# 64-row causal attention: narrow score pieces packed into full bank pairs, small pieces moved inside a slot

**Profiler page.** How to read it: one execution, slowest core, us unless ns; L and a number is a source line. 1 busy time by engine, 2 the same in 40 slices (tenths; PEclk the granted TensorE clock), 3 DMA queues, 4 the chain that set the end, 5 groups by cost and what they waited for, 6 DMA issues and landing times.

```text
span 1369.8 us, 33524 instructions
## 1 busy us (share of the span) xinstructions
PE 1179.5 (86%) x11723; PEld 694.2 (51%) x11724; DVE 875.0 (64%) x1745; ACT 709.2 (52%) x1343; POOL 428.8 (31%) x397
## 2 busy tenths in 40 slices
PE   4768699999894836769999999999999999999997
PEld 4546567777563512246776444444444444444445
DVE  6745467787475887736666566666666666666633
ACT  4445366666442612535555555555555555555554
POOL 1067634444476027720000122222211222222220
PEclk9889899999997956989999999999999999999998
DMA  9522112111112001412221000000000000000002
GB/s 293 228 88 88 46 53 57 56 56 46 35 52 78 8 14 49 134 51 61 61 61 53 6 10 10 10 10 9 10 2 10 10 9 11 9 10 2 18 17 62
DMA packets 66260, 64.80 MB, mean 47 GB/s; under 512 B 11984, under 2 KB 57624, under 8 KB 66032
## 3 DMA queue, kind: packets, MB, share of 16 engines
q1 hardware_dynamic: 55632, 37.16, 9.2%
q0 software_dynamic: 10528, 26.23, 5.9%
HBM read 33.86 MB, written 29.23 MB: 46 GB/s over the span
## 4 chain that ended last, share of the span: by engine, by line
PE 60%; POOL 11%; issue 9%; DVE 8%; ACT 7%; DMA 2%; DVEq 1%; SPq 0%; ACTq 0%; POOLq 0%
PE PS L1213 17%; PE PS L1235 10%; POOL slots_in L343 10%; PE PS L507 10%; ACT arena L1339 6%; PE PS L1179 4%; PE PS L530 4%; PE PS L518 3%; PE PS L532 2%; PE PS L495 1%; DVE maxima L1412 1%; PE PS L1246 1%; PE PS L1219 1%; POOL arena L361 1%; DMA arena<-slots_out,slot 1%
## 5 line engine op out<-in xcount | busy, mean ns | idle before, releaser
L1412 DVE TENSOR_REDUCE maxima<-PS 128x2 f32<-128x1024 f32 (+3 forms) x384 | 366.0, 958 | 205.0 <-PE PS L1185 140.8
L1339 ACT ACTIVATE arena<-PS 128x1024 f32<-128x1024 f32 (+3 forms) x384 | 306.3, 811 | 271.4 <-PE PS L1219 164.1
L1213 PE MATMUL PS<-arena 64*128 64x512 f16 (+3 forms) x2304 | 254.6, 327 | 17.7 <-ACT arena L1339 11.1
L1504 POOL CAST arena<-arena 128x1024 f16<-128x1024 f32 x27 | 28.0, 1038 | 536.7 <-ACT arena L1327 536.7
L343 POOL DMA_INDIRECT slots_in<-XN,slot x128 | 136.8, 1069 | 148.4 <-DVE slot L867 100.3
L1213 PEld LDWEIGHTS PS<-arena 64*128 64x128 f16 x2304 | 85.0, 94 | 188.0 <-issue 96.4
L507 PE MATMUL PS<-weights,xeT 128*128 x852 | 164.9, 331 | 4.1 <-ACT xeT L655 0.6
L1235 PE MATMUL PS<-arena 128*32 128x512 f32 (+3 forms) x1536 | 163.9, 499 | 3.8 <-ACT arena L1339 3.7
L1179 PE MATMUL PS<-arena 64*128 64x512 f16 (+3 forms) x768 | 130.7, 338 | 39.1 <-DVE arena L1403 15.6
L1213 PE MATMUL PS<-arena,shift_unit 64*128 64x512 f16 (+3 forms) x768 | 125.9, 325 | 0.0
L530 PE MATMUL PS<-weights,arena 103*128 (+1 forms) x497 | 98.5, 274 | 8.2 <-DVE ye L961 7.1
(11 more groups left out here) (178 smaller groups left out, 1904.0 us busy)
## 6 DMA issues: line engine op xcount, KB each, us to landing
slots_in<-gat POOLq DMA_DIRECT2D x2, 4608.0 KB, 21.0
xe<-slots_in SPq DMA_DIRECT2D x142, 64.0 KB, 1.8
slots_out<-ye SPq DMA_DIRECT2D x142, 64.0 KB, 1.5
arena<-in_w_in SPq DMA_DIRECT2D x4, 816.0 KB
arena<-in_b_in SPq DMA_DIRECT2D x1, 3264.0 KB, 18.0
arena<-in_w SPq DMA_DIRECT2D x4, 704.0 KB
X<-in_x SPq DMA_DIRECT2D x4, 512.0 KB, 6.3
slots_in<-XN,slot POOLq DMA_INDIRECT x128
```

The costliest lines, as they stand in the source:

```text
L1213: mm = pe.matmul(PS[:, first + half, 0:width], left[rows, keys] if n < 3 else left[rows, :], right[rows, q % 2, c, m, queries], start=(n = ...
L1339: act.activation(prob1[:, x % 2, 2 * m:2 * m + 2, 0:width], banks[:, :, 0:width], ACT.Exp, scale=RANK ** -0.5).then_inc(exp1_done, 1)
L1412: dve.tensor_reduce(maxima1[:, q % 2, :, m, column], banks[:, :, 0:width], AX.X, ALU.max).then_inc(aux_free, 1)
```

**Starting point.**

| | before |
|---|---|
| median of 3 runs | 1369.3 us (1368.02 to 1370.43) |
| profiled execution: its own time, its span | 1371.56 us, 1369.8 us |
| TensorE (PE) busy over the span | 1179.5 us, 86% |
| VectorE (DVE) busy | 875.0 us, 64% |
| ScalarE (ACT) busy | 709.2 us, 52% |
| L1339 exponentials | 384 instructions, 306.3 us busy |
| L1412 block maxima | 384 instructions, 366.0 us busy |

**Reference program.**

```python
x = x + _L0_attn_ref(xn, ...) + _L0_ffn_ref(xn, ...)
xn = _layernorm(x, axis=-1)
x = x + _L1_attn_ref(xn, ...) + _L1_ffn_ref(xn, ...)

def _L1_attn_ref(hidden_states, basis_w, core, head_residual, v_w, v_b, o_w, o_b):
    latent = jnp.einsum('btc,rc->btr', hidden_states, basis_w)      # rank 64
    ...
    head_mats = core_sym[None] / float(H) + centered
    lt = jnp.einsum('btr,hrs->bhts', latent, head_mats)
    att = jnp.einsum('bhts,bus->bhtu', lt, latent) * (1.0 / math.sqrt(R))
    att = jnp.where(causal[None, None], att, jnp.float32(-jnp.inf))
    att = jax.nn.softmax(att, axis=-1)
    ...
    y = att @ v
    ...
    y = y @ o_w.T + o_b
```

**Modification.** Slots become 10 for each group. A slot now lists, for each use, its pieces (m, key tile, first column, width). In each chunk, the pieces of 384 and of 128 columns share a use, and the two of 256 columns (m = 0 and 1) form a slot with one use only. The same for the blocks, of which 384 stays alone, and pieces of 256, and of 128, are two to a use. The products themselves stay. A group has 18 score uses (24 before) and 20 block uses (24 before). The small uses go between a slot's values and its second score use, and some to another slot.

```diff
-        SLOTS = [(0, j, P * j, 512 - P * j) for j in range(4)] + [(1, j, max(512, P * j), min(512, SEQ - P * j)) for j in range(TB)]
+        def full(m, t):
+            return m, t, 0, 512
+
+        def score_slots(c):
+            own = 4 * c
+            return [(c, [[full(0, j)], [full(1, j)]]) for j in range(own + 1)] + \
+                   [(c, [[(m, own + 1, 0, 384), (m, own + 3, 384, 128)] for m in range(2)]),
+                    (c, [[(0, own + 2, 0, 256), (1, own + 2, 256, 256)]])]
+
+        def block_slots(c):
+            full_tiles = [3] if c == 0 else [7]
+            own = 4 * c
+            return [(c, [[full(0, i)], [full(1, i)]]) for i in full_tiles] + \
+                   [(c, [[(m, own + 2, 0, 384)] for m in range(2)]),
+                    (c, [[(m, own + 1 - n, 256 * m, 256 - 128 * n) for m in range(2)] for n in range(2)])]
+        SLOTS = score_slots(0) + score_slots(1)
+        BLOCKS = block_slots(0) + [(0, [[full(0, i)], [full(1, i)]]) for i in range(4, TB)] + block_slots(1)
         NS = len(SLOTS)
-        BLOCKS = [(3, 0), (2, 0), (1, 0), (0, 0), (4, 0), (5, 0), (6, 0), (7, 0), (7, 1), (6, 1), (5, 1), (4, 1)]
...
         def small_uses(q, x):
 
-            return ([("latent", q + 1, 1)] if x == 0 and q + 1 < NG else []) + \
-                   ([("shift", q, 1)] if x == 0 and q > 0 else []) + \
-                   ([("output", q - 1)] if x == 3 and q > 0 else []) + \
-                   ([("shift", q + 1, 0)] if x == 4 and q + 1 < NG else []) + \
+            return ([("shift", q, 1)] if x == 0 and q > 0 else []) + \
+                   ([("latent", q + 1, 1)] if x == 1 and q + 1 < NG else []) + \
+                   ([("output", q - 1)] if x == 2 and q > 0 else []) + \
+                   ([("shift", q + 1, 0)] if x == 3 and q + 1 < NG else []) + \
                    ([("latent", q + 2, 0)] if x == 7 and q + 2 < NG else [])
...
             def values(q, x):
...
-                for h in range(HG):
-
-                    v0 = ((b * TB + j) * HEADS + g * HG + h) * (HD + 1)
-                    mm = pe.matmul(PS[32 * h:32 * h + 32, 6 + c, lo - 512 * c:lo - 512 * c + width],
-                                   v_flat[:, v0:v0 + 32], prob1[:, x % 2, h, 0:width],
-                                   start=(j == 0), stop=(x in (3, NS - 1)), tile_position=(0, 32 * h))
+                tiles = [(j, at_col, width) for m, j, at_col, width in uses[0] if m == 0]
+                for j, at_col, width in tiles:
+                    for h in range(HG):
+
+                        v0 = ((b * TB + j) * HEADS + g * HG + h) * (HD + 1)
+                        mm = pe.matmul(PS[32 * h:32 * h + 32, 6 + c, 512 - width:512],
+                                       v_flat[:, v0:v0 + 32], prob1[:, x % 2, h, at_col:at_col + width],
+                                       start=(j == 0), stop=(x in (2, NS - 1)), tile_position=(0, 32 * h))
...
                         values(q, x - 1)
                     elif q > 1:
                         values(q - 1, NS - 1)
-                    scores(q, x, 1)
+                    for use in small_uses(q, x):
+                        small(use)
+                    if len(SLOTS[x][1]) == 2:
+                        scores(q, x, 1)
                     if q + 1 < NG:
                         block(q + 1, x, 1)
-                    for use in small_uses(q, x):
-                        small(use)
...
-                act.activation(prob1[:, x % 2, 2 * m:2 * m + 2, 0:width], banks[:, :, 0:width],
-                               ACT.Exp, scale=RANK ** -0.5).then_inc(exp1_done, 1)
+                if len(SLOTS[x][1]) == 2:
+                    act.activation(prob1[:, x % 2, 2 * n:2 * n + 2, :], banks, ACT.Exp, scale=RANK ** -0.5).then_inc(exp1_done, 1)
+                else:
+                    act.activation(prob1[:, x % 2, :, 0:256].rearrange("p (m a) t -> p m a t", m=2),
+                                   banks.rearrange("p a (m t) -> p m a t", m=2),
+                                   ACT.Exp, scale=RANK ** -0.5).then_inc(exp1_done, 1)
...
-                dve.tensor_reduce(maxima1[:, q % 2, :, m, column], banks[:, :, 0:width], AX.X, ALU.max).then_inc(aux_free, 1)
+                if len(pieces[n]) == 1:
+                    dve.tensor_reduce(maxima1[:, q % 2, :, m, column], banks[:, :, 0:width], AX.X, ALU.max).then_inc(aux_free, 1)
+                else:
+                    dve.tensor_reduce(maxima1[:, q % 2, :, :, column], banks.rearrange("p a (m t) -> p a m t", m=2)[:, :, :, 0:width],
+                                      AX.X, ALU.max).then_inc(aux_free, 1)
...
```

More of the change, by code:

```diff
@@ L1024, in two_layers @@
         NS = len(SLOTS)
-        BLOCKS = [(3, 0), (2, 0), (1, 0), (0, 0), (4, 0), (5, 0), (6, 0), (7, 0), (7, 1), (6, 1), (5, 1), (4, 1)]
-        PROLOGUE = ([("latent", 0, 0)] + [("block", 0, x, m) for x in range(4) for m in range(2)]
-                    + [("shift", 0, 0), ("latent", 0, 1)] + [("block", 0, x, m) for x in range(4, NS) for m in range(2)]
+        assert len(BLOCKS) == NS
+        PROLOGUE = ([("latent", 0, 0)] + [("block", 0, x, n) for x in range(3) for n in range(2)]
+                    + [("shift", 0, 0), ("latent", 0, 1)] + [("block", 0, x, n) for x in range(3, NS) for n in range(2)]
@@ L1041, in all_uses @@
                 for x in range(NS):
-                    for m in range(2):
-                        yield "score", q, x, m
+                    for n in range(2):
+                        if n < len(SLOTS[x][1]):
+                            yield "score", q, x, n
                         if q + 1 < NG:
-                            yield "block", q + 1, x, m
-                    yield from small_uses(q, x)
+                            yield "block", q + 1, x, n
+                        if n == 0:
+                            yield from small_uses(q, x)
             yield "output", NG - 1
@@ L1105, in two_layers @@
                 m = 2 * (q - 2) if q <= NG - 2 else 2 * (q - 1)
-                for step, x in enumerate(((1, 2, 3, 5), (8, 9, 10, 11))[i]):
+                for step, x in enumerate(((1, 2, 4, 5), (6, 7, 8, 9))[i]):
                     COMBINES[q, x] = (m + 2 * i, step // 2, step % 2)
@@ L1165, in latent_heads, with block @@
                 mm.then_inc(lt_made if pooled(use) else aux_full, 1)
-            def block(q, x, m):
-                use = ("block", q, x, m)
+            def block(q, x, n):
+                use = ("block", q, x, n)
                 wait_for_banks(use)
-                i, c = BLOCKS[x]
-                if x in (0, 4) and m == 0:
-                    wait_for_latent(q, i // 4, False)
+                c, pieces = BLOCKS[x]
+                if x in (0, 3) and n == 0:
+                    wait_for_latent(q, x // 3, False)
@@ L1173, in block @@
                 b, _ = group_of(q)
                 first, _ = banks_of(use)
-                width = min(512, (i + 1) * P - 512 * c)
-                own = (i + 1) * P - 512 * c <= 512
                 halves = [slice(64 * half, 64 * half + 64) for half in range(2)]
-                for half, rows in enumerate(halves):
-                    mm = pe.matmul(PS[:, first + half, 0:width], lt_hi[rows, q % 2, i // 4, m, (i % 4) * P:(i % 4 + 1) * P],
-                                   lat_hi[rows, b * SEQ + c * 512:b * SEQ + c * 512 + width], start=True, stop=not own)
@@ L1181, in block @@
[L1181 to L1186, removed]
+                for m, i, at_col, width in pieces[n]:
+                    own = i // 4 == c
+                    for half, rows in enumerate(halves):
+                        mm = pe.matmul(PS[:, first + half, at_col:at_col + width],
+                                       lt_hi[rows, q % 2, i // 4, m, (i % 4) * P:(i % 4 + 1) * P],
+                                       lat_hi[rows, b * SEQ + c * 512:b * SEQ + c * 512 + width], start=True, stop=not own)
+                    if own:
+                        for x2 in range(2):
+                            for half, rows in enumerate(halves):
+                                skip = 64 if half != x2 else 0
+                                mm = pe.matmul(PS[:, first + half, at_col + width - P + skip:at_col + width],
+                                               ident16[x2][rows, :], query_mask[x2][rows, skip:], start=False, stop=(x2 == 1))
@@ L1197, in turn_shift, with scores @@
                              identh[:]).then_inc(aux_full, 1)
-            def scores(q, x, m):
-                use = ("score", q, x, m)
+            def scores(q, x, n):
+                use = ("score", q, x, n)
                 wait_for_banks(use)
-                c, j, lo, width = SLOTS[x]
-                if x in (0, 4) and m == 0:
+                c, pieces = SLOTS[x]
+                if x in (0, 3) and n == 0:
                     wait_for_latent(q, c, True)
@@ L1207, in scores @@
                 first, _ = banks_of(use)
```

(70 more changed lines are left out.)

**Estimate beforehand.** TensorE was taken as the bound. Waits of some 2.5 us a group plus 0.4 of switching, less 0.3, left 2.6; over 14 groups 36 us, plus 2 for groups 0 and 15: 1369.3 - 38 = 1331 us, range 1319 to 1348.

**Outcome.** The edit saved 2.5% of the run time.

The kernel took 1335.22 us (median of 4 runs, 1333.55 to 1335.98), beside 1368.85 us for the kernel before; the ratio is 0.9751, 95% interval [0.9734, 0.9768], which is 33.6 us less. The profiled execution took 1334.5 us, with a span of 1332.7 us.

The account below looks back on a forecast made before the run.

Parts of the forecast that it names:

- TensorE bounds the stage, and only its waits and its switches between kinds of work can be won: Changed stage: TensorE busy 48.15 of 50 us, its products stay; only bank-pair waits and switches can be won.
- The 2 us forecast for the first and the last group: Groups 0 and 15, outside the 14 counted groups, may add 2 us of saving.
- The waits ahead of the narrow pieces close, with some saving on switches, about 1.8 us a group: Narrow slots' blocks: idle 0.28 and 0.34 us, about 1.2 us a group; 512-to-384-column step 0.2; switches 0.4.
- switches, forecast at 0.4 us: TensorE, per group: two values slots fewer save perhaps 0.4 us of switching between kinds of work.
- The moves end the 0.75 us wait after the shift and the 0.3 us wait behind latent and shift, since values cover the read: Scores after small uses: waits of about 0.75 and 0.3 us a group close, values before moved uses covering the read.
- New waits take 0.3 us a group back: Per group: new waits may take 0.3 us back, which leaves 2.6 us of saving.
- a late latent: Latent, a slot later, reaches its first user late: about 3 us a group, about 1375 us; slower overall had chance 0.06.

**Why the prediction came out right, and where its steps missed.**

The forecast was 1331 us (1319 to 1348); the kernel took 1335.2 us, 33.6 us less than before (ratio 0.9751 [0.9734, 0.9768]), and 38 us had been forecast. That the sum came so close is in part luck, for three of its terms missed in ways that partly cancel: in each group, packing brought 0.34 us more than forecast, moving the small pieces 0.17 us less, and the new waits took 0.35 us more. The main cause is the packing: with the small pieces of work put back in their old places, and only the narrow pieces packed, the kernel took 1335.4 us, 32.0 us less than the kernel before in the same session.

**TensorE bounds the stage, and only its waits and its switches between kinds of work can be won: right.** The matmuls stayed the same in number, TensorE was busy for 36.65 of 37.52 us in a group, and 14 groups became shorter by 33.4 us in the trace, most of them from 39.89 to 37.52 us. The 2 us forecast for the first and the last group are not settled: the traces show 2.2 us behind the 14 groups, and the time ahead of them varies by more than that between the runs, with the first output transposes at 760.6 to 767.2 us.

**The waits ahead of the narrow pieces close, with some saving on switches, about 1.8 us a group: right that they close, and somewhat small.** A narrow score use gave TensorE too little to do until ScalarE had read the bank pair of three places back (idle times of the weight loads of 0.28 and 0.34 us). With packing alone, these are gone from the chain, and a group is 2.14 us shorter. The forecast had counted the idle times of weight loads as TensorE's; time without any matmul fell by only 0.75 us a group, from 1.78 to 1.03 us, and the other 1.4 us came out of the busy time of the same matmuls, whose ends are modelled. How much of that is short waits and how much switches, forecast at 0.4 us, no run shows.

**The moves end the 0.75 us wait after the shift and the 0.3 us wait behind latent and shift, since values cover the read: wrong for the moves by themselves, and only in part right with packed slots.** With the moves alone the kernel took 1374.6 us, slower than before by a ratio of 1.0052 [1.0028, 1.0077]: second scores waited for the first exponential of their own slot, for the values in front of them, those of a piece of 128 columns, take only 0.36 us, and scores behind the output waited for VectorE. On packed slots the moves are worth 0.88 us a group (37.75 us with packing alone, 36.87 us with the moves and without the overlap below). There too, TensorE stands idle for 0.16 to 0.18 us ahead of second scores, until the exponential of first scores is done, twice in a group: the values of the slot with one use take 0.57 us, since both uses' heads share one key tile. The prediction had let values cover such reads.

**New waits take 0.3 us a group back: too small.** Of the two terms that made the sum come out high, this and the moves, it is the larger. The latent's new slot put GpSimd's subtraction (2.13 us) on top of VectorE's weighted sum of gathered rows, which took 2.21 us in place of 0.34 us; the maxima behind it came late, and TensorE waited for them. That cost 0.65 us in each of 13 groups, 8.4 us in the traces (the 14 periods take 521.3 us with the overlap, 512.9 us without it). With the sum one slot later the kernel took 1322.8 us (ratio 0.9663 [0.9621, 0.9705]), with the latent one slot earlier 1323.7 us (0.9681 [0.9639, 0.9723]), both with the sum at 0.34 us and groups of 36.87 us. These times are about 12 us below that of the whole change; what exceeds the 8.4 us lies outside the 14 periods or between the sessions, in which the kernel before itself differs by 1.5 us. So 2.14 us a group come from packing, 0.88 us from the moves, and 0.65 us go back to the overlap: 2.37 us. The prediction had named a late latent as its strongest way to a slower time, of about 3 us a group. The latent was not late for its user: no wait of TensorE in this stage of the trace is put down to GpSimd or a DMA. Its move did harm by another way, on an engine that was busy for two thirds of the time and off the bounding path.

The Trainium skill, "SBUF — State Buffer", section "SBUF: two separate sides", says that a VectorE operation with two inputs in SBUF and a GpSimd operation reading SBUF exclude each other from a shared port pair, the later one waiting for the whole of the other. The trace agrees: the sum, which started 0.07 us behind the subtraction, ended 0.15 us after it, while maxima read from PSUM took their usual 1.23 us beside the subtraction in the run with the sum one slot later.

**What to carry to other kernels.**

Where uses of very different length go through one short ring of buffers, cost each use against the read that it has to cover; packing short ones to full length can end waits with no work saved. Price a move of small pieces with the slots that it will meet, because the same move cost 0.36 us a group on unpacked slots and gave 0.88 us on packed ones. When a piece moves in time, list also what its followers on the other engines will now run beside.

**What the runs showed of the hardware.**

The operation held up by another engine shows in these profiles as a longer busy time and not as a wait: 2.21 us of "work" for a sum of 128x128 that takes 0.34 us. A group's largest duration against its median (2217 and 349 ns for the weighted sums after the change) finds it, while the list of waits names only its followers. VectorE's small scaling of maxima to f16 (L1454) looks alike: it took 0.41 us at 905.54 in the trace after, in place of 0.17 us, while GpSimd was issuing an indirect DMA from 905.00 to 905.94. Of the 13 scalings that started during such an issue, 12 took 0.40 or 0.41 us and one 0.17 us; the 15 others took 0.17 or 0.18 us. No run moved one away from the issue, so the cause is not shown.
